# First FFN of a four-layer kernel: rounding, turning, copying and widening the rows in two halves

## The edit

The rows are rounded in two halves of four batches (1,024 columns a pass instead of 2,048), and the product of scales for the relu is computed ahead of them. TensorE turns a half into one bank (bank 5), ScalarE copies it with one instruction, and widening goes over all eight feature blocks of the first half of the rows, then over those of the second. The ring for widening has five banks instead of six. The second half is turned and copied after the fifth tile: `turn_x8(1)` follows five tiles on TensorE, `copy_x8(1)` follows five relus on ScalarE. VectorE takes sixteen maxima over 512 columns instead of eight over 1,024.

```diff
--- before.py
+++ after.py
@@ -506,20 +506,34 @@
             pe.wait_ge(value_ready, 8)
             values(8)
             pe.wait_ge(key_split, 2 * PARTS)
-            ps8 = PS[:, 0:2, :].bitcast(BF16).rearrange("p c (b t) -> p c b t", b=B)
-            for b in range(B):
-                pe.wait_ge(x8_ready, 1)
-                for c in range(DC):
-                    t = nc.tensor.transpose(ps8[:, c, b, :], X8[:, b, c * P:(c + 1) * P], T.ident16[:, :])
-            t.then_inc(x8_turned, 1)
-            pe.wait_ge(x8T_ready, 2)
-            for k in range(2 * L0_FC):
-                if k >= 6:
-                    pe.wait_ge(r_ready, k - 5)
-                for c in range(DC):
-                    t = nc.tensor.matmul(PS[:, k % 6, :], F.WFC8[:, c, (k // 2) * P:(k // 2 + 1) * P],
-                                         X8T[:, c, (k % 2) * HALF:(k % 2 + 1) * HALF], start=(c == 0), stop=(c == DC - 1))
-                t.then_inc(fc_mm, 1)
+            ps8 = PS[:, 5, :].bitcast(BF16).rearrange("p (c b t) -> p c b t", c=DC, b=B // 2)
+
+            def turn_x8(h):
+
+                pe.wait_ge(x8_ready, h + 1)
+                if h:
+                    pe.wait_ge(x8T_ready, h)
+                for b in batches_of(h):
+                    for c in range(DC):
+                        t = nc.tensor.transpose(ps8[:, c, b % 4, :], X8[:, b, c * P:(c + 1) * P], T.ident16[:, :])
+                t.then_inc(x8_turned, 1)
+
+            def widen(first, end):
+
+                for k in range(first, end):
+                    h, f = k // L0_FC, k % L0_FC
+                    pe.wait_ge(x8T_ready, h + 1)
+                    if k >= 5:
+                        pe.wait_ge(r_ready, k - 4)
+                    for c in range(DC):
+                        t = nc.tensor.matmul(PS[:, k % 5, :], F.WFC8[:, c, f * P:(f + 1) * P],
+                                             X8T[:, c, h * HALF:(h + 1) * HALF], start=(c == 0), stop=(c == DC - 1))
+                    t.then_inc(fc_mm, 1)
+
+            turn_x8(0)
+            widen(0, 5)
+            turn_x8(1)
+            widen(5, 2 * L0_FC)
             pe.wait_ge(value_ready, B * PC)
             pe.wait_ge(amax_ready, 2)
             nc.tensor.transpose(PS[0:1, 7, 0:P], F.amax[:, 3:4], T.ident[:, :]).then_inc(amax_turned, 1)
@@ -565,14 +579,24 @@
             keys(1)
             value_tiles(0)
             value_tiles(8)
-            act.wait_ge(x8_turned, 1)
-            for c in range(DC):
-                nc.scalar.activation(X8T[:, c, :], PS[:, c, :].bitcast(BF16), ACT.Copy).then_inc(x8T_ready, 1)
+
+            def copy_x8(h):
+                act.wait_ge(x8_turned, h + 1)
+                nc.scalar.activation(X8T[:, :, h * HALF:(h + 1) * HALF], PS[:, 5, :].bitcast(BF16).rearrange("p (c n) -> p c n", c=DC),
+                                     ACT.Copy).then_inc(x8T_ready, 1)
+
+            def relus(first, end):
+                for k in range(first, end):
+                    h, f = k // L0_FC, k % L0_FC
+                    act.wait_ge(fc_mm, k + 1)
+                    nc.scalar.activation(H[:, f, h * HALF:(h + 1) * HALF], PS[:, k % 5, :], ACT.Relu,
+                                         scale=F.deq[:, 0:1]).then_inc(r_ready, 1)
+
+            copy_x8(0)
             act.wait_ge(dequant_ready, 1)
-            for k in range(2 * L0_FC):
-                act.wait_ge(fc_mm, k + 1)
-                nc.scalar.activation(H[:, k // 2, (k % 2) * HALF:(k % 2 + 1) * HALF], PS[:, k % 6, :], ACT.Relu,
-                                     scale=F.deq[:, 0:1]).then_inc(r_ready, 1)
+            relus(0, 5)
+            copy_x8(1)
+            relus(5, 2 * L0_FC)
             act.wait_ge(inv_ready, 2)
             for f in range(L0_FC):
                 nc.scalar.activation(H[:, f, :], H[:, f, :], ACT.Square, scale=F.square[:, 1:2]).then_inc(v_ready, 1)
@@ -588,15 +612,19 @@
             nc.vector.tensor_reduce(F.amax[:, 2:3], T.XN[:, :, :], AX.XY, ALU.max,
                                     apply_absolute_value=True).then_inc(amax_ready, 1)
             make_scales(nc, dve, steps, T, F, 1, 2, 1, 7, 6, amax_turned, scale_ready, scale_spread, inv_ready)
-            steps.mark(nc.vector.tensor_scalar(V[:, :], T.XN[:, :, :].rearrange("p b d -> p (b d)"), F.inv[:, 2:3], None, ALU.mult))
+            nc.vector.tensor_tensor(F.deq[:, 0:1], F.scale[:, 0:1], F.scale[:, 2:3], ALU.mult).then_inc(dequant_ready, 1)
+            for h in range(2):
+                some = slice(h * 1024, (h + 1) * 1024)
+                rows = slice(4 * h, 4 * h + 4)
+                steps.mark(nc.vector.tensor_scalar(V[:, some], T.XN[:, rows, :].rearrange("p b d -> p (b d)"), F.inv[:, 2:3], None, ALU.mult))
+                steps.settle()
+                to_fp8_grid(nc, steps, V[:, some], MAGIC[:, some], X8[:, rows, :].rearrange("p b d -> p (b d)")).then_inc(x8_ready, 1)
+            for k in range(2 * L0_FC):
+                h, f = k // L0_FC, k % L0_FC
+                dve.wait_ge(r_ready, k + 1)
+                steps.mark(nc.vector.tensor_reduce(F.SC[:, 24 + k:25 + k], H[:, f, h * HALF:(h + 1) * HALF], AX.X, ALU.max))
             steps.settle()
-            to_fp8_grid(nc, steps, V[:, :], MAGIC[:, :], X8[:, :, :].rearrange("p b d -> p (b d)")).then_inc(x8_ready, 1)
-            nc.vector.tensor_tensor(F.deq[:, 0:1], F.scale[:, 0:1], F.scale[:, 2:3], ALU.mult).then_inc(dequant_ready, 1)
-            for f in range(L0_FC):
-                dve.wait_ge(r_ready, 2 * f + 2)
-                steps.mark(nc.vector.tensor_reduce(F.SC[:, 24 + f:25 + f], H[:, f, :], AX.X, ALU.max))
-            steps.settle()
-            nc.vector.tensor_reduce(F.amax[:, 3:4], F.SC[:, 24:24 + L0_FC], AX.X, ALU.max).then_inc(amax_ready, 1)
+            nc.vector.tensor_reduce(F.amax[:, 3:4], F.SC[:, 24:24 + 2 * L0_FC], AX.X, ALU.max).then_inc(amax_ready, 1)
             dve.wait_ge(amax_turned, 2)
             steps.mark(nc.vector.tensor_reduce(F.top[:, 3:4], PS[0:1, 7, 0:P], AX.X, ALU.max))
             steps.settle()
```

## What the kernel has to compute

```python
def _fp8_matmul(x2d, w):
    scale_x = jnp.maximum(jnp.max(jnp.abs(x2d)) / FP8_MAX, 1e-06)
    scale_w = jnp.maximum(jnp.max(jnp.abs(w)) / FP8_MAX, 1e-06)
    x8 = (x2d / scale_x).astype(jnp.float8_e4m3fn)
    w8 = (w / scale_w).astype(jnp.float8_e4m3fn)
    out = jnp.matmul(x8.astype(x2d.dtype), w8.astype(x2d.dtype).T)
    return out * (scale_x * scale_w)

h = _fp8_matmul(x2d, w_fc)          # 256 -> 1024
h = jnp.square(jax.nn.relu(h))
out = _fp8_matmul(h, w_proj)        # 1024 -> 256
x = x + out                         # x2d was layernorm(x)
```

## Baseline

| | before |
|---|---|
| median of 3 runs | 929.06 us |
| runs | 924.05, 929.06, 949.9 us |
| profiled execution, own time | 927.29 us |
| its span in the trace | 925.4 us |
| mean granted clock of TensorE | 0.977 |
| TensorE matmul busy | 827.7 us (89%) |
| VectorE busy | 493.7 us (53%) |
| ScalarE busy | 307.3 us (33%) |
| rounding of the rows starts | at 78.13 us of the span |
| maximum over the last relu tiles ends | at 102.88 us |

### Its profile

One profiled execution on the slowest core, in us unless ns is written; L12 is line 12 of the kernel. 1 busy time (PEld: TensorE's weight loads), 2 busy tenths in 40 slices (PEclk: granted clock), 3 DMA queues, 4 the chain that ended last, 5 costly groups with the idle time before them and its releaser, 6 DMA issues. The chain is left out here.

```text
span 925.4 us, 17182 instructions
## 1 busy us (share of the span) xinstructions
PE 827.7 (89%) x6833; PEld 649.7 (70%) x6833; DVE 493.7 (53%) x1036; ACT 307.3 (33%) x496; POOL 215.8 (23%) x234
## 2 busy tenths in 40 slices
PE   4886768899999988998999999999998887898996
PEld 3673267654444776667888999999986565886675
DVE  4886886677883475434413343333217589542224
ACT  3245622155556434651111121221212342022441
POOL 1000000367879220000240000000060100243551
PEclk9999799899999999999999999999999989999999
DMA  7803217425210000005990011111031000542334
GB/s 224 268 10 103 75 32 184 94 55 151 55 37 2 24 1 1 3 3 170 391 397 18 29 36 46 35 39 37 23 92 60 9 2 2 167 135 82 103 97 154
DMA packets 63921, 79.77 MB, mean 86 GB/s; under 512 B 8723, under 2 KB 57091, under 8 KB 62563
## 3 DMA queue, kind: packets, MB, share of 16 engines
q1 hardware_dynamic: 58931, 68.10, 23.9%
q0 software_dynamic: 3408, 9.33, 2.9%
q10 hardware_dynamic: 1504, 1.25, 0.5%
HBM read 54.62 MB, written 23.63 MB: 85 GB/s over the span
## 5 line engine op out<-in xcount | busy, mean ns | idle before, releaser
L1882 PE MATMUL PS<-XN,arena 128*128 128x128 f32 x920 | 106.5, 275 | 0.0
L1882 PEld LDWEIGHTS PS<-XN,arena 128*128 128x128 f32 x920 | 104.6, 192 | 0.1
L1109 PE MATMUL PS<-ident 128*128 128x128 f32 x694 | 93.2, 286 | 9.9 <-PEq L2672 9.2
L1819 PE MATMUL PS<-XNT,arena 128*128 128x256 f32 x448 | 102.0, 385 | 0.0
L1109 PEld LDWEIGHTS PS<-ident 128*128 128x128 f32 x694 | 87.7, 201 | 13.0 <-issue 11.2
L988 DVE TENSOR_REDUCE arena<-PS 128x2 f32<-128x512 f32 x128 | 81.9, 685 | 25.5 <-PE PS L843 25.3
L1819 PEld LDWEIGHTS PS<-XNT,arena 128*128 128x128 f32 x448 | 86.0, 193 | 11.7
L955 ACT ACTIVATE arena<-PS 128x1024 f32<-128x1024 f32 x64 | 65.2, 1024 | 59.7 <-PE PS L865 57.3
L799 POOL TENSOR_TENSOR arena<-arena 128x1024 f32<-128x1024 f32 x32 | 75.2, 2353 | 21.3 <-PE PS L890 18.4
L2138 DVE TENSOR_TENSOR arena<-CTX,PS 128x256 f32<-128x256 f32 x56 | 23.4, 421 | 95.3 <-ACT CTX L2006 95.3
L2210 DVE TENSOR_TENSOR XN<-CTX,PS 128x640 f32<-128x640 f32 x23 | 18.9, 822 | 101.8 <-ACT CTX L2034 101.8
(11 more groups left out here) (317 smaller groups left out, 1397.3 us busy)
## 6 DMA issues: line engine op xcount, KB each, us to landing
arena<-in_l2f_gate_up SPq DMA_DIRECT2D x10, 1280.0 KB
arena<-in_l2f_down SPq DMA_DIRECT2D x10, 640.0 KB
scr_k<-arena SPq DMA_DIRECT2D x24, 192.0 KB, 2.5
arena<-scr_k SPq DMA_DIRECT2D x8, 576.0 KB
arena<-scr_q SPq DMA_DIRECT2D x24, 192.0 KB
arena<-in_l3f_gate_up SPq DMA_DIRECT2D x10, 352.0 KB
named_rows<-arena SPq DMA_DIRECT2D x1, 2967.0 KB, 26.7
arena<-named_rows SPq DMA_DIRECT2D x23, 129.0 KB, 2.1
```

The costliest lines, as they stand in the source:

```text
L1109: nc.tensor.matmul(T.PS[:, bank, 0:P], T.ident[:, :], T.ident[:, :], start=True, stop=True)
L1819: t = nc.tensor.matmul(PS[:, up_bank(n), half * QUARTER:(half + 1) * QUARTER], WSGU[p // 4][:, c, half * cols + starts[k]:half * cols + st ...
L1882: i = nc.tensor.matmul(HELD_GU[t % 2][:, j * P:(j + 1) * P], HELD[t % 2][j // chunks][:, c, j % chunks * P:(j % chunks + 1) * P], ROWST[:, ...
```

## Forecast, written ahead of the run

It took one chain from x scale to the hidden layer's maximum, some 25 of 925 us, as the bound. The last maximum moves from 102.88 to 99.0 or 101.6 us, winning likeliest 2.6; forecast 926.0 us, range 917 to 936.

## Measured

Faster: a run takes 0.54% less time than it did.

| | before | after |
|---|---|---|
| median | 928.53 us (11 runs) | 921.62 us (11 runs) |
| lowest, highest | 923.1, 949.9 us | 916.65, 925.78 us |
| ratio after / before | | 0.9946, 95% interval 0.992 to 0.9971 |
| profiled execution, own time | 927.29 us | 925.66 us |
| its span | 925.4 us | 923.4 us |

The account below looks back on a forecast made before the run.

Parts of the forecast that it names:

- bounded the stretch: Between the x scale and the hidden layer's maximum, some 25 us of 925, one chain over VectorE, TensorE and ScalarE sets the pace.
- everything behind hangs on its last maximum: Later stages of the block wait for the last maximum, at 102.88 us before; they are untouched and shift whole.
- the first half is ready early: VectorE rounds half the rows in about 4.3 us, ready near 82.6 us; ScalarE has value tiles until 84.93 us.
- widening starts some 3.8 us earlier: After a first copy of 1 us, widening starts near 86.0 us instead of 89.8; not all 3.8 us are kept.
- the second copy costs ScalarE 1 us: The second half's copy on ScalarE stands between relu 5 and relu 6 and takes 1 us there.
- since it has no more than five banks: TensorE, in the widening, waits for the second copy for lack of banks; no separate size is given.
- 6.46 and 0.69 us: After the second copy, eleven relus at ScalarE's pace take 6.46 us; the tail behind the last relu is about 0.69 us.
- 99.0 us at full clock: The hidden layer's last maximum ends near 99.0 us if TensorE keeps full clock, against 102.88 us before.
- nearly throughout: With TensorE at half clock for nearly all the widening, relus come every 0.86 us; last maximum near 101.6 us.
- a maximum over 512 columns at 0.64 us: Each finer maximum on VectorE takes an estimated 0.64 us; splitting adds about 1 us of work in all.
- 1.17 us for one over 1,024: VectorE took 1.17 us for each pair of halves in the kernel before, when it had work waiting.
- way to the other side: Half clock over all sixteen tiles, plus copy and 2 us round trip: last maximum 103.1 us or later, kernel about 930 us.

## Afterwards

### Why the prediction was right, and where it was too low

The main cause of the 5.0 us is that widening starts earlier: the first half of the rows is turned and copied while the second is still being rounded. "Stretch" is again the time from the end of the reciprocal that gives the scale of the rows to the end of the last maximum of the hidden layer: 24.98 us before, 19.87 us after. With only that overlap undone (the first turn held until all rows were rounded) it took 24.32 us, and the kernel stood at 1.0016 of before.

The sum, closed by traces. From the kernel before to the same with spare matmuls that keep TensorE busy: -1.83 us (24.98 to 23.15), all of it clock. From there to the changed kernel with the overlap undone and TensorE kept busy too: +0.18 us (23.33). From there to the changed kernel: -3.46 us, the overlap by itself at full clock. Together 5.11 us. By place instead of cause, the last 3.28 us are three terms: the first relu comes 3.84 us earlier (12.36 to 8.52 us behind the reciprocal; 3.46 of it the overlap, 0.38 since only half the rows have to be turned and copied ahead of it), the row of sixteen relus, with the second copy in it, lasts 0.93 us longer (9.35 to 10.28), and the tail behind the last relu is 0.37 us shorter (1.44 to 1.07).

- The prediction bounded the stretch and said that everything behind hangs on its last maximum: right. 34.35 us lie between that maximum and the next block in both profiles, so that what is won there arrives at the end.
- It said that the first half is ready early but must wait for the value tiles on ScalarE, so that widening starts some 3.8 us earlier: right. With these tiles in the way, 3.84 us were won at the first relu at equal clock.
- It said that the second copy costs ScalarE 1 us: right (0.93 us). It also said that TensorE has to wait for it "since it has no more than five banks", and counted a loss from that: this was the step that failed. The five banks come free again with each relu, and tiles 5, 6 and 7 (counted from 0) still belong to the first half of the rows; TensorE computed them during the copy. It then waited 0.60 us, for the copied rows and not for a bank, and ScalarE had no idle time from it. With turn and copy moved behind the eighth tile, where no such tile is left, ScalarE idled 1.04 us and the stretch grew by 1.87 us, part of it through the clock. How much the prediction had put down for the wait it doesn't say. The terms it names (start of widening at 86.0, five relus at 0.59, 1 us of copy, 6.46 and 0.69 us) come to 97.1 us; its 99.0 us at full clock leave 1.9 us for the first tile and the wait. The first tile took 0.47 us, and the wait nothing.
- It left the clock open, with half clock "nearly throughout" as one end, and so put the likeliest saving at 2.6 us, in the middle. Measured was the full-clock end: 1.00 throughout. About 1 us hangs on it with the late turn (24.32 against 23.33 us, without and with spare matmuls), 1.83 us in the kernel before. With hindsight there was a hint: before, TensorE waited 3.12 and 2.03 us around the transposes, and the earlier start leaves only the second of the two (2.07 us in the profile after).
- It put a maximum over 512 columns at 0.64 us; they came every 0.594 us. Its figure of 1.17 us for one over 1,024, said to be with work waiting, was in truth the pace of ScalarE's relus, two to a maximum; with all work waiting eight took 9.10 us, one every 1.13 us. Nothing hung on that. What it didn't say is that the finer maxima are a condition of the whole: with the maxima over 1,024 columns left in, the stretch took 24.06 us, since a maximum over both halves can't start before the ninth tile.
- Its way to the other side, half clock over all tiles, didn't happen, and even with half clock at the beginning and the late start the kernel came no higher than 1.0016 of before.

So the direction and the mechanism were right, and the size was not: a saving of 1.3 to 3.9 us, likeliest 2.6, was forecast, and the stretch saved 5.11 us, more than the upper end. In the terms of the prediction the last maximum came at 97.76 us (101.63 in the profile after, less the 3.87 us by which its stretch begins later) where it had 99.0 at full clock, 1.24 us earlier. That the measured 921.62 us lies inside 917 to 936 says little: that range is mostly the spread of single executions, several times the effect, and would have held no gain at all as well.

What hedging was fair: the three profiles of versions in which TensorE waits over 3 us ahead of its first transposes all show the fall, though not at the same place (about 10.2, 8.4 and 10.8 us behind the reciprocal); the three with no such wait, and no more than 2.07 us ahead of the first tile, don't show it there, nor do the two with spare matmuls. That is known only now, from one profile for each version.

The Trainium skill, VectorE: DVE Perf Modes, in the section on the TRN2 errata, says of operations on SBUF that many small tiles pay a fixed latency for each. The trace agrees in single durations: two maxima over 512 columns are 2 x 0.676 = 1.35 us against 1.22 for one over 1,024. One behind the other it is less, 2 x 0.594 = 1.19 against some 1.13 us. In this case the price is hardly on the path: with a relu from ScalarE every 0.582 us, VectorE lost about 0.12 us over the last eleven.

### What to carry to other kernels

When a producer is split in halves, look at three places and not only at the earlier start: who is still busy when the first half is ready (here ScalarE with value tiles, which set the start), whether the consumer has first-half work left to cover the second hand-over (three tiles here; without them ScalarE idled 1.04 us, of which about 0.76 is the hand-over by itself, and the clock fell besides), and whether the reduction at the end can also take halves (4.19 of 5.11 us hung on that). Such conditions don't add up: undoing the overlap alone cost 4.45 us, undoing the finer maxima alone 4.19. A wait that is short by itself can cost again through TensorE's clock; spare matmuls into an idle bank are a cheap way to find out how much.

### What the runs showed of the hardware

A fall to half clock costs in places that the change doesn't touch, and differs between executions. The same block of score matmuls in the first attention, ahead of the stretch, in the timeline of the kernel before:

```profile
31.11 3.84 PE L343 MATMUL PS<-arena,CTXT 128*128 128x128 f32 x32
```

and in that of the kernel after:

```profile
32.01 5.47 PE L343 MATMUL PS<-arena,CTXT 128*128 128x128 f32 x32
```

3.84 us against 5.47 us for the same 32 matmuls; the granted clock of the window 30 to 36 us was 1.00 in the first and 0.72 in the second. This is part of why the profiled execution of the kernel after reached the stretch 3.87 us late: 0.90 us it was late already, 1.63 us are this block, and 1.34 us came behind it, where the clock from 66 to 72 us was 0.80 against 1.00. The three profiles that reached the stretch near 82 us all took 5.47 us for this block, the five that reached it at 78 to 79 us all 3.84. So single spans, 925.4 and 923.4 us, say little on a change of 5 us.

Spare matmuls held the clock at 1.00 in both experiments that used them. The Trainium skill, TensorE: Matmul & The Clock Gate, under What's actually happening, puts it as "the default state is throttled, and activity releases the throttle", and the traces here agree: 1.00 with TensorE kept busy; 0.50 from about 88.3 us on in the kernel before, after a wait of 3.12 us, 16 transposes and into another wait of 2.03 us, and 1.00 again from about 95 us, with the matmuls going since 89.82. With the second turn and copy behind the eighth tile it fell at about 96.1 us, after a wait of only 2.33 us (TensorE busy 0.39 of the 2.5 us from 93.27 on), while in the kernel after a wait of 2.07 us passed without a fall. In the kernel before with only the finer maxima it fell at about 87.4 us, inside the same wait of 3.12 us that the kernel before had passed at 1.00. So the length of the last wait alone doesn't decide.

ScalarE's relus took 0.69 us when each had to be waited for, and came every 0.58 us when tiles were ready (eleven in 6.51 us). The Trainium skill, ScalarE: Activation LUTs, under What ACT_TABLE_LOAD costs, gives about 93 ns of overlap between ACTIVATEs back to back; here it is some 110 ns, and the measurement decides.
